# Expert matmuls in float32 instead of three rounded products, in a fused RWKV and mixture-of-experts kernel

## The edit

The expert weights and the gathered tiles stay float32, and each tile takes four float32 matmuls. All splits of the weights (ScalarE, GpSimd, VectorE) and of the gathered tiles (VectorE) are gone, as is the second register with the place of the weights. All eight experts' weights are awaited before the first tile. TensorE reads the next tile's expert number in the middle of the present tile's matmuls. GpSimd issues the gather of tile k + 6 ahead of the scatter of tile k (before: the gather of tile k + 5). VectorE writes the ids of the full tiles before their experts, and one of the last tiles' additions before both; ScalarE normalises tile 0 before two late copies. Experts load in another order.

```diff
-AHEAD = 5
-POOL_EXPERTS = 6
-        w_e_raw = place("w_e_raw", [P, EXPERTS, CH, H], F32, at=base)
-        w_e_lo = place("w_e_lo", [P, EXPERTS, CH, H], F32R, at=base)
+        w_e = place("w_e", [P, EXPERTS, CH, H], F32, at=base)
-        w_e_hi = place("w_e_hi", [P, EXPERTS, CH, H], F32R, at=base + 4 * mat)
-        xgT = [place(f"xgT{n}", [P, 2, CH, P], F32R, at=xgT_at + n * 2 * 4 * CH * P) for n in range(3)]
+        xgT = [place(f"xgT{n}", [P, CH, P], F32, at=xgT_at + n * 4 * CH * P) for n in range(3)]
...
@@ SyncE @@
             sp.wait_ge(mixed_f32, BLOCKS * 6)
-            load_experts((0, 1))
+            load_experts((6, 7))
...
             sp.wait_ge(k_filled, CHUNKS)
+            load_experts((0, 1))
+            sp.wait_ge(v_filled, CHUNKS)
             load_experts((2, 3))
-            sp.wait_ge(v_filled, CHUNKS)
-            load_experts((4, 5))
...
-            load_experts((6, 7))
+            load_experts((4, 5))
...
@@ TensorE @@
-            def expert(k, n, p):
-
-                pe.wait_ge(turned_lo, k + 1)
+            def expert_of(numbers, k):
+                return pe.value_load(numbers[0:1, bass.ds(k, 1)], min_val=0, max_val=EXPERTS - 1)
+
+            def expert(k, n, e, following=None):
+
+                ahead = None
+                pe.wait_ge(turned_moved, k + 1)
                 pe.wait_ge(y_taken, k + (TILES + 1))
                 for c in range(CH):
-                    for a, w in ((HI, w_e_hi), (HI, w_e_lo), (LO, w_e_hi)):
-                        mm = pe.matmul(y_ps[:, n % 2, :], xgT[n % 3][:, a, c, :],
-                                       w[:, bass.ds(p, 1), c, :].rearrange("p u o -> p (u o)"),
-                                       start=(c == 0 and (a, w) == (HI, w_e_hi)), stop=(c == CH - 1 and a == LO))
+                    mm = pe.matmul(y_ps[:, n % 2, :], xgT[n % 3][:, c, :], w_e[:, bass.ds(e, 1), c, :].rearrange("p u o -> p (u o)"),
+                                   start=(c == 0), stop=(c == CH - 1))
+                    if c == 1 and following is not None:
+                        ahead = expert_of(*following)
                 mm.then_inc(expert_filled, 1)
...
+            for e in range(EXPERTS):
+                pe.wait_ge(we_loaded[e], 16)
+            e = expert_of(expert_full, 0)
             for k in range(FULL):
                 turn(k + 2, (k + 2) // RING, (k + 2) % RING)
-                expert_of_full(k)
+                e = expert(k, k % RING, e, (expert_full, k + 1) if k + 1 < FULL else None)
...
@@ ScalarE @@
-            def expert_hi(e):
-                act.wait_ge(we_loaded[e], 16)
-                act.activation(w_e_hi[:, home(e)], w_e_raw[:, home(e)], ACT.Copy).then_inc(we_hi, 1)
...
             for k in range(FULL):
                 move_gathered(k + 3, (k + 3) % RING)
+                norm2(k, k % RING)
                 if k == 0:
                     move_last(2)
                     move_last(3)
-                norm2(k, k % RING)
...
@@ GpSimd @@
-            for c in range(CH - 1):
+            for c in range(CH):
                 leave(last, c)
-            expert_lo(0)
-            leave(last, CH - 1)
-            for e in range(1, POOL_EXPERTS):
-                expert_lo(e)
...
             for k in range(SORTED):
-                if RING <= k + AHEAD < SORTED:
-                    if k + AHEAD == FULL:
+                if k + RING < SORTED:
+                    if k + RING == FULL:
                         late_rows()
-                    gather(k + AHEAD)
+                    gather(k + RING)
                 scatter(k)
...
@@ VectorE @@
-            tile_experts(FULL, taken[:, 1:], iota_row, after_full, expert_full, slot_full)
+            add_last(0)
+            shift_last(0)
             link(dve.tensor_tensor(left_end[:], ranked[:, 1, :], taken[:], ALU.subtract))
             link(dve.tensor_tensor(n_left[:], counts[:, 0, 1:], n_taken[:], ALU.subtract))
-            add_last(0)
-            shift_last(0)
             dve.wait_ge(listed, 1)
             dve.tensor_copy(left_row[:], lists_ps[:, FULL:FULL + LEFT])
             dve.tensor_scalar(ids_full[:, :, 0], lists_ps[:, 0:FULL], -1.0, None, ALU.add).then_inc(ids_ready, 1)
+            tile_experts(FULL, taken[:, 1:], iota_row, after_full, expert_full)
             add_last(1)
             shift_last(1)
-            expert_lo(6)
...
-            def split_gathered(k, n):
-                dve.wait_ge(turned_hi, k + 1)
-                dve.tensor_tensor(xgT[n % 3][:, LO], turned_ps[n % 2], xgT[n % 3][:, HI].bitcast(F32), ALU.subtract).then_inc(turned_lo, 1)
```

More of the change, by code:

```diff
@@ L190, in build @@
         expert_full = place("expert_full", [P, FULL], I32)
-        slot_full = place("slot_full", [P, FULL], I32)
         expert_mixed = place("expert_mixed", [P, MIXED], I32)
-        slot_mixed = place("slot_mixed", [P, MIXED], I32)
         left_row = place("left_row", [P, LEFT], F32)
@@ L220, in build @@
         xgT_at = temps_at + 4 * RING * ROW
-        xgT = [place(f"xgT{n}", [P, 2, CH, P], F32R, at=xgT_at + n * 2 * 4 * CH * P) for n in range(3)]
+        xgT = [place(f"xgT{n}", [P, CH, P], F32, at=xgT_at + n * 4 * CH * P) for n in range(3)]
         x1T_last = place("x1T_last", [P, 2, CH, P], F32, at=state_at - 2 * 4 * H)
-        assert xgT_at + 3 * 2 * 4 * CH * P <= state_at - 2 * 4 * H
+        assert xgT_at + 3 * 4 * CH * P <= state_at - 2 * 4 * H
         rows_last = place("rows_last", [P, TPB, H], F32, at=state_at)
@@ L246, in build @@
         tile_e = place("tile_e", [P, MIXED], F32)
-        moved_e = place("moved_e", [P, MIXED], F32)
         assert cursor[0] <= diff_at + 4 * H
@@ L340, in build @@
             sem("ids_ready"), sem("tiles_ready"), sem("last_loaded"), sem("last_stored"))
-        we_loaded, we_hi = [sem(f"we_loaded{e}") for e in range(EXPERTS)], sem("we_hi")
-        we_split = sem("we_split")
+        we_loaded = [sem(f"we_loaded{e}") for e in range(EXPERTS)]
         bias_loaded, bias_added = [sem(f"bias_loaded{n}") for n in range(BIAS_RING)], sem("bias_added")
         gathered, scattered = [sem(f"gathered{n}") for n in range(RING)], [sem(f"scattered{n}") for n in range(RING)]
-        turned, turned_hi, turned_lo = sem("turned"), sem("turned_hi"), sem("turned_lo")
+        turned, turned_moved = sem("turned"), sem("turned_moved")
         expert_filled, mean2_ready, squared = sem("expert_filled"), sem("mean2_ready"), sem("squared")
@@ L356, in wait_apart @@
                     eng.sem_inc(waits_passed, 1)
-        def home(e):
-            return (e + EXPERTS - 2) % EXPERTS
         block = ctx.enter_context(nc.Block())
@@ L396, in load_experts @@
                 for e in experts:
-                    sp.dma_start(w_e_raw[:, home(e)], we_v[e]).then_inc(we_loaded[e], 16)
+                    sp.dma_start(w_e[:, e], we_v[e]).then_inc(we_loaded[e], 16)
             def step(s):
@@ L676, in turn @@
                 pe.wait_ge(gathered[n], r * 16 + 16)
-                wait(pe, turned_lo, k - 1)
+                wait(pe, turned_moved, k - 1)
                 parity = n % 2
@@ L681, in turn @@
                 mm.then_inc(turned, 1)
-            def expert(k, n, p):
-                pe.wait_ge(turned_lo, k + 1)
+            def expert_of(numbers, k):
[3 more added lines that the diff above has]
+                pe.wait_ge(turned_moved, k + 1)
                 pe.wait_ge(y_taken, k + (TILES + 1))
                 for c in range(CH):
-                    for a, w in ((HI, w_e_hi), (HI, w_e_lo), (LO, w_e_hi)):
-                        mm = pe.matmul(y_ps[:, n % 2, :], xgT[n % 3][:, a, c, :],
-                                       w[:, bass.ds(p, 1), c, :].rearrange("p u o -> p (u o)"),
-                                       start=(c == 0 and (a, w) == (HI, w_e_hi)), stop=(c == CH - 1 and a == LO))
+                    mm = pe.matmul(y_ps[:, n % 2, :], xgT[n % 3][:, c, :], w_e[:, bass.ds(e, 1), c, :].rearrange("p u o -> p (u o)"),
+                                   start=(c == 0), stop=(c == CH - 1))
+                    if c == 1 and following is not None:
+                        ahead = expert_of(*following)
                 mm.then_inc(expert_filled, 1)
[L694 to L703, removed]
+                return ahead
             out_last(0)
@@ L741, in _ @@
                     list_mixed()
-            pe.wait_ge(we_split, EXPERTS)
             pe.wait_ge(tiles_ready, 2)
@@ L745, in _ @@
             with pe.Fori(0, rounds) as r:
+                e = expert_of(expert_mixed, r * RING)
                 for m in range(RING):
@@ L748, in _ @@
                     turn(r * RING + (k + 2), r + (k + 2) // RING, (k + 2) % RING)
-                    expert_of_mixed(r * RING + k, r * RING + m, k % RING)
+                    e = expert(r * RING + k, k % RING, e, (expert_mixed, r * RING + (m + 1)) if m + 1 < RING else None)
+            e = expert_of(expert_mixed, rounds * RING)
             for m in range(rounds * RING, MIXED):
@@ L753, in _ @@
```

(29 more changed lines are left out.)

## The program it belongs to

```python
x = layernorm(x + attn(x))            # shift-mix, k/v/r projections, wkv scan, output projection
probs = softmax(xt @ wg)              # 4096 tokens, 8 experts
idx = argmax(probs); gate = probs[idx]
expert_out = einsum('nh,eoh->neo', xt, W) + b
out = sum_e onehot(idx)[e] * gate * expert_out[:, e]   # only the chosen expert counts
x = layernorm(x + out)
```

## The kernel as it stood

| what | before |
|---|---|
| median of 3 runs | 684.97 us (683.03 to 684.98) |
| the profiled execution: time, span | 683.71 us, 681.7 us |
| busy in the span: PE, DVE, ACT, POOL | 591.1, 565.0, 403.0, 319.4 us |
| 480 to 500 us: PE, DVE, POOL busy | 9.58, 18.24, 15.88 of 20 us; granted clock 0.66 |
| 500 to 510, 530 to 540, 540 to 560 us | granted clock 0.83 in each |
| 600 to 660 us, three stretches of 20 us: PE busy | 19.42, 19.08, 19.06 us; clock 1.00 |
| splits of expert weights (L1157) on POOL | 24, 38.0 us in all, from 442 to 494 us |
| slot lists (L1501), 128x1024, on DVE | 2284 ns each while POOL splits, 1216 ns later |
| idle of PE ahead of a tile's transposes (L680), until a gather landed | 5.9 us (2 times) and 2.6 us (3 times) |

### Its profile

One profiled execution on the slowest core, in us unless ns is written; L12 is line 12 of the kernel. 1 busy time (PEld: TensorE's weight loads), 2 busy tenths in 40 slices (PEclk: granted clock), 3 DMA queues, 4 the chain that ended last, 5 costly groups with the idle time before them and its releaser, 6 DMA issues. The chain is left out here.

```text
span 681.7 us, 8970 instructions
## 1 busy us (share of the span) xinstructions
PE 591.1 (87%) x2484; PEld 435.7 (64%) x2485; DVE 565.0 (83%) x873; ACT 403.0 (59%) x735; POOL 319.4 (47%) x237
## 2 busy tenths in 40 slices
PE   0676779999999999999999999987669779899992
PEld 0464666676677777668668668743448657677771
DVE  7959898999999999999999899799866658576661
ACT  3356475487477567766756756543446446587763
POOL 4744545444443551552462453276841435456541
PEclk9779898999999999999999999898779879899996
DMA  8030010032032022003104106246153566757650
GB/s 306 5 123 1 0 62 0 1 108 63 15 104 67 16 78 76 31 32 122 31 4 151 32 0 232 91 171 197 62 187 80 159 189 188 206 178 220 210 163 6
DMA packets 36565, 67.63 MB, mean 99 GB/s; under 512 B 8560, under 2 KB 8560, under 8 KB 36532
## 3 DMA queue, kind: packets, MB, share of 16 engines
q1 hardware_dynamic: 30292, 48.29, 22.5%
q0 software_dynamic: 6240, 18.94, 8.8%
HBM read 50.17 MB, written 18.88 MB: 101 GB/s over the span
## 5 line engine op out<-in xcount | busy, mean ns | idle before, releaser
L1083 POOL TENSOR_TENSOR mixed<-unsplit,mixed 128x1024 fp32r<-128x1024 f32 x44 | 104.4, 2395 | 133.8 <-ACT mixed L762 133.8
L511 PE MATMUL kb<-mixed,w_kvr 128*128 128x512 f32 x384 | 99.6, 410 | 23.8 <-DVE mixed L1437 16.9
L689 PE MATMUL y_ps<-w_e_hi,xgT 128*128 x312 | 111.0, 418 | 7.3 <-issue 5.2
L511 PE MATMUL vb<-mixed,w_kvr 128*128 128x512 f32 x384 | 102.8, 419 | 14.4 <-DVE evn L1275 8.9
L511 PE MATMUL rb<-mixed,w_kvr 128*128 128x512 f32 x384 | 101.8, 415 | 5.7 <-DVE ee L1289 4.7
L511 PEld LDWEIGHTS kb<-mixed,w_kvr 128*128 128x128 f32 x384 | 74.7, 198 | 42.6 <-issue 16.5
L529 PE MATMUL y_ps<-w_o,rw 128*128 128x512 f32 x224 | 100.7, 592 | 0.0
L511 PEld LDWEIGHTS vb<-mixed,w_kvr 128*128 128x128 f32 x384 | 74.5, 198 | 36.1 <-DVE evn L1275 11.7
L511 PEld LDWEIGHTS rb<-mixed,w_kvr 128*128 128x128 f32 x384 | 73.4, 193 | 27.8 <-DVE ee L1289 5.9
L1226 DVE SCALAR_TENSOR_TENSOR unsplit<-diff,vec,xb 128x512 f32<-128x512 f32 x96 | 74.2, 833 | 8.1 <-PE kb L511 6.1
L1093 POOL TENSOR_TENSOR ee<-ee,state 128x512 f32<-128x512 f32 x32 | 34.9, 1092 | 96.2 <-DVE state L1259 95.5
(11 more groups left out here) (227 smaller groups left out, 1104.6 us busy)
## 6 DMA issues: line engine op xcount, KB each, us to landing
bias<-b_experts SPq DMA_DIRECT2D x39, 256.0 KB
w_e_raw<-w_experts SPq DMA_DIRECT2D x8, 1024.0 KB, 8.2
rows<-x SPq DMA_DIRECT2D x28, 256.0 KB, 2.6
x_rows<-rows SPq DMA_DIRECT2D x28, 256.0 KB, 2.1
xb<-xT SPq DMA_DIRECT2D x4, 1026.0 KB, 5.3
xb<-xT SPq DMA_DIRECT2D x3, 1024.0 KB, 5.1
w_raw<-w_square SPq DMA_DIRECT2D x2, 1024.0 KB, 10.4
xb<-xT SPq DMA_DIRECT2D x2, 512.0 KB, 5.3
```

What stands on the lines that cost most here:

```text
L511: mm = pe.matmul(bank, w_kvr[m][:, a, h, o:o + P], mixed[m][:, bb, h, :], start=(k == 0), stop=(k == 3 * CH - 1))
L689: mm = pe.matmul(y_ps[:, n % 2, :], xgT[n % 3][:, a, c, :], w[:, bass.ds(p, 1), c, :].rearrange("p u o -> p (u o)"), start=(c == 0 and (a, ...
L1083: pool.tensor_tensor(mixed[m][:, LO, 2 * hp:2 * hp + 2, :], unsplit[m][:, LO, 2 * hp:2 * hp + 2, :], mixed[m][:, HI, 2 * hp:2 * hp + 2, :] ...
```

## Forecast, written ahead of the run

The prediction took VectorE to bound the stretch ahead of the expert stage and TensorE the stage itself. A start 16 us earlier and a stage 10 us longer gave 685 - 16 + 10 = 679 us, between 668 and 690 us.

## Timing with the edit

The kernel now needs 3.3% less time.

| what | before | after |
|---|---|---|
| median | 684.98 us (683.03 to 685.92, 4 runs) | 662.04 us (661.18 to 663.65, 4 runs) |
| ratio after / before | | 0.967, 95% interval 0.964 to 0.970 |
| span of the profiled execution | 681.7 us | 660.7 us |
| ids of the full tiles written | 497.38 us | 477.34 us |
| first expert matmul | 511.45 us | 491.22 us |

The account below looks back on a forecast made before the run.

Parts of the forecast that it names:

- 12 us from the splits and 4 us from the order and the rest: Ahead of the expert stage: ending GpSimd's weight splits gives 12 us, listing order and smaller items 4 us; start 16 us earlier.
- The terms that the prediction named behind the ids: Ahead of the stage: dropping one split of 2.29 us and most of a 1.3 us issue gap, within the 4 us.
- TensorE binds in the stage, and a tile becomes 3.86 us: Expert stage: float32 lifts a tile from 3.22 to about 3.86 us, so 39 tiles add 25 us.
- the waits and the slow clock return about 15 of 23 us: Expert stage: 23 us are waits and lower clock; about 15 return through gathers ahead of scatters, no VectorE split, a read-ahead.
- a stage 10 us longer: Expert stage: 25 us more for float32 tiles, about 15 us of waits returned, so some 10 us longer.
- the forecast of 6 us: Whole kernel: start 16 us earlier, stage 10 us longer, so 679 us instead of 685 us.
- The reason given for the return: Expert stage: gathers ahead of scatters, no split on VectorE and a read-ahead should return about 15 us of waits.
- The prediction's way to a slower end: Start only 5 us earlier, waits return only 10 us: 695 us at worst, more likely 690 us; slower had chance 0.23.

## Review

### Why the stage began 20 us earlier and did not get longer

**The main cause of the measured outcome.** The expert stage starts 20.2 us earlier (first expert matmul at 491.22 us instead of 511.45 us) and is as long as before (156.2 against 157.0 us). The larger part of the head start comes from GpSimd's 24 weight splits: with them cut to slivers in the kernel before, the stage began 13.8 us earlier, 15.1 us when the 1.4 us are counted by which that execution already lagged, and the kernel took 669.1 instead of 684.8 us. They cost it through VectorE, which bound this stretch: its operation on 128x192 took 1.30 us beside a split and 0.36 us without, shifts and a cast of 128x18 took 1.19 us against 0.18 us, the three slot lists 6.71 us against 3.51 us. From the timeline of the kernel before:

```profile
453.22 4.94 POOL L1157 TENSOR_TENSOR w_e_lo<-w_e_raw,w_e_hi 128x512 fp32r<-128x512 f32 x4
...
453.32 1.19 DVE L1559 TENSOR_SCALAR counts_i<-counts_i 128x18 int32<-128x18 int32 x1
454.55 1.19 DVE L1560 TENSOR_SCALAR counts_i<-counts_i 128x18 int32<-128x18 int32 x1
455.77 1.19 DVE L1561 CAST whole<-counts_i 128x18 f32<-128x18 int32 x1
...
483.68 6.71 DVE L1501 TENSOR_TENSOR place_early<-slot_q,iota_q 128x1024 fp32r<-128x1024 f32 x3
```

These small operations start 1.22 to 1.23 us apart, as the splits do (four in 4.94 us). Where a split took 1.04 us, in the changed kernel with splits put back, they started 1.00 us apart: VectorE got through one of them per split. Splits put back into the changed kernel, in a form that took 27.4 us instead of 38.0 us, cost 8.8 us.

The Trainium skill, "SBUF — State Buffer", section "SBUF: two separate sides", says that GpSimd and VectorE share one pair of ports, that it is held exclusively for a whole instruction, and that a VectorE operation with two inputs in SBUF, or in a performance mode that uses both ports, can be blocked by it. The trace agrees: two-input operations of 128x192 and the one-input shifts and cast each took the pace of the splits. In which mode the one-input operations ran is not shown. Not everything was slowed: with the splits put back, a reduction of 128x192 kept its 0.35 us beside them, and in the kernel before a two-input comparison of 128x768 kept its 0.95 us.

**The step "12 us from the splits and 4 us from the order and the rest" was undersized.** The splits came to 15 us, and about 5 us are left for the rest. The prediction had counted about 18 us lost by VectorE to the splits, and took off 6 us because TensorE's projections would then bind; 3 us came off. Of the rest, the traces show about 4.4 us ahead of the ids, none of it run alone. From the last slot list to the ids it took 4.3 us with the old order and no splits, and 2.7 us after. ScalarE's rounding of one expert's weights, 1.89 us, stood ahead of a small operation for which VectorE waited 2.94 us; after, it waited 1.14 us. About 1 us more was gained before that, where VectorE had waited 1.6 us for ScalarE behind another such rounding. The terms that the prediction named behind the ids, one split of 2.29 us on VectorE and an issue gap of 1.3 us, returned almost nothing: from the ids to the first expert matmul it took 14.1 us before and 13.9 us after, as TensorE's projection of the last rows took 5.89 us, at a granted clock of 0.50 from 480 to 485 us, instead of 4.42 us.

**The step "TensorE binds in the stage, and a tile becomes 3.86 us" held.** Tiles stand 3.87 us apart. The changed kernel with twelve rounded matmuls a tile took 638.4 us with 3.23 us between tiles and a stage of 132.0 us, so float32 costs 24.2 us, against 25 us forecast.

**The step "the waits and the slow clock return about 15 of 23 us" failed, and with it the forecast of a stage 10 us longer.** All of it came back: 156.2 us is 24.2 us more than 132.0 us, the stage with hardly a wait. This step is 11 of the 15 us by which the spans' difference (21.0 us) exceeded the forecast of 6 us; the head start is the other 4. The error was to treat the waits as separate costs, 8 us of which would stay, with no reason given for the 8. They had one main source. In the kernel before each gather was issued behind a scatter that waited for its own tile's normalisation, and at 3.22 us a tile the data landed just too late. Three holes of 1.9 to 3.4 us ran TensorE dry, the granted clock stood at 0.62 to 0.74 in windows behind them, and ahead of the first matmul after each stood another 0.3 to 1.2 us. With the gather alone moved ahead by one tile the kernel before took 664.0 us, its stage 135.2 us instead of 157.0 us. So at most 3.2 us (135.2 against 132.0 us) are left for the split of each gathered tile on VectorE, the second register and the reading ahead together; about 1.4 us of it, by estimate, is one window of 5 us at a granted clock of 0.72 at the start of the 135.2 us.

**The reason given for the return was wrong as well: in this change it is not the new order of gathers that ends the waits.** With the old order put back alone, the changed kernel took 662.06 us against 662.04 us (0.968 and 0.967 of the kernel before), and its stage stayed at 156.2 us; with ScalarE's late copies put back too, 663.5 us and 157.6 us. In float32 the old order costs next to nothing:

| stage, us | gather behind the scatter | gather ahead of the scatter |
|---|---|---|
| rounded, 3.22 us a tile | 157.0 | 135.2 (with the splits), 132.0 (without) |
| float32, 3.87 us a tile | 156.2 | 156.2 |

The two are not additive. Counted tile by tile late in the stage, a tile's first transpose followed the issue of its gather by 5.9 us in float32 with the old order and by 9.7 us with the new. With rounded matmuls and the new order it followed by 7.1 us with VectorE's splits and by 6.6 to 7.2 us without. The old order takes one tile off that, as it does in float32; a rounded tile is 3.22 us, which leaves 3.4 to 4.0 us, an estimate from these figures; and landing took a median of 3.9 to 5.2 us and up to 8.1 us in the traces that show it. So the slower pace gives the old order just the time that it lacks at the rounded pace. A kernel with rounded matmuls, the old order and no splits on VectorE was not run, so that the pace alone decides rests on this estimate. Moving from the upper left to the lower right looks free, because float32's 24 us stand where the waits stood. The prediction's way to a slower end, with the waits returning only 10 us and the start only 5 us earlier, had both sizes wrong in the same direction.

What stays open: what the removed ScalarE and VectorE splits, the order of listing and the order of loads are each worth of the last 5 us of the head start. The traces suggest the division above, but none of them was run alone.

### What to carry to other kernels

Waits in a pipeline with one common source are not a list of costs: find what issues late, then ask at which pace of the bounding engine it stops mattering. Slower arithmetic there may be free until the late issue is mended, and the two changes must be judged apart: here rounded matmuls with the new order and no splits took 638.4 us, but with a result three times too large, and correct ones need the low parts that this change took out. Before work is put on an engine that idles, look at what the binding engine's small operations cost beside it: 38 us of splits on GpSimd, for which no row shows an engine waiting, moved the end by 15 us.

### What the runs showed of the hardware

- Holes of 1.9, 2.5 and 3.4 us in TensorE's stream were each followed by a window of 5 us at a granted clock of 0.72, 0.74 and 0.69. What the windows lack of 1.00 adds up to about 1.7, 1.7 and 3.4 us, an estimate: from two thirds of the hole to as much again. A wait of 1.1 us was followed by 1.00. The stage of the changed kernel, with no hole, held 1.00 from 500 us to its last matmul.
- One float32 product of 128x128 by 128x512 is recorded as two matmuls 0.43 us apart, 0.86 us; three rounded products take 0.70 us. Leaving the rounded form for the simpler one costs 0.65 us for four products.
- GpSimd's subtraction of 128x512 took 1.03 us at least with one tensor as both inputs and 1.26 us at least with two. In the mean it took 1.18 and 1.61 us, and up to 2.02 and 2.26 us: beside VectorE's large operations the splits were slowed as well.
